# Row normalization moved to ScalarE as scale and shift, and router logits from 16-bit parts

## The edit

From batch 2 on the rows are normalized on ScalarE as `x * rs + sh` with `sh = -mean * rs`, where VectorE did `(x - mean) * rs`; ScalarE's step stands between its high part of kv-out and its second key part. VectorE makes the shift. The first router weight is stored twice side by side, so the hidden product fills 128 PSUM rows, two copies of the 64 hidden values. ScalarE writes the 16-bit high part of all 128 rows, VectorE overwrites rows 64 to 127 with the low part, and a logits matmul over 128 rows sums both parts at once; it is done for the high and for the low part of the second weight. The logits now wait for VectorE's low part (`r_lo`), where they waited for ScalarE's Relu (`r_d`).

```diff
 def norm(b, q):                                # ScalarE, new
+    act.wait_ge(sh_d, b - 1)
+    act.wait_ge(xlo_d, b)
+    for t in range(TB):
+        ins = A(xn[:, t, :], xs[:, q, t * C:(t + 1) * C], ACT.Identity, bias=sh[:, q, t:t + 1],
+                scale=rs[:, q, t:t + 1])
+    ins.then_inc(xn_d, 1)
 def router(b):                                 # ScalarE
-    A(rr[:, :], bank[N_B][0:HID, :], ACT.Relu, ...).then_inc(r_d, 1)
+    A(rr[:, :], bank[N_B][:, :], ACT.Relu, ...).then_inc(r_d, 1)
+    act.wait_ge(r_d, b + 1)
+    act.wait_ge(lg_ps, b)
+    A(rh, rr[:, :], ACT.Copy, scale=S_H).then_inc(r_hi, 1)
 def batch(b, q, g):                            # ScalarE
     kvo_hi(b)
+    norm(b + 2, q)
     k_part(b + 1, 1)
 def shift(b, q):                               # VectorE, new
+    V.scalar_tensor_tensor(out=sh[:, q, :], in0=mu[:, q, :], scalar=-1.0, in1=rs[:, q, :],
+                           op0=ALU.mult, op1=ALU.mult).then_inc(sh_d, 1)
 def router_lo(b):                              # VectorE, new
+    dve.wait_ge(r_hi, b + 1)
+    V.scalar_tensor_tensor(out=rh[HID:P, :], in0=rr[HID:P, :], scalar=S_H, in1=rh[HID:P, :],
+                           op0=ALU.mult, op1=ALU.subtract).then_inc(r_lo, 1)
 def batch(b, q, g):                            # VectorE
     scale(b + 2, q)
+    shift(b + 2, q)
+    router_lo(b + 1)
     k_part(b + 1, 0)
     kvo_lo(b)
-    norm(b + 2, q)
     k_part(b + 1, 1)
     logits(b + 1)
 ...
     scale(1, 1)                                # VectorE, ahead of the loop
+    dve.wait_ge(w2r_hi, 1)
+    V.scalar_tensor_tensor(out=Wr2[:, 1, :], in0=wr2s[:, :], scalar=S_W, in1=Wr2[:, 0, :],
+                           op0=ALU.mult, op1=ALU.subtract).then_inc(w2r_lo, 1)
+    router_lo(0)
     norm(1, 1)
 def router_logits(b):                          # TensorE
-    pe.wait_ge(r_d, b + 1)
+    pe.wait_ge(r_lo, b + 1)
     for t in range(TB):
-        ins = mm(bank[N_B][:, t * E:(t + 1) * E], rr[:, t * P:(t + 1) * P], wr2s[:, :], start=True, stop=True)
+        for m in range(2):
+            ins = mm(bank[N_B][:, t * E:(t + 1) * E], rh[:, t * P:(t + 1) * P], Wr2[:, m, :],
+                     start=(m == 0), stop=(m == 1))
     ins.then_inc(lg_ps, 1)
```

## The program it belongs to

```python
xn = (x - mean(x)) / sqrt(var(x) + 1e-5)             # per row
q, k, v = split(xn @ W_qkv.T);  q, k = relu(q) + 1e-6, relu(k) + 1e-6
kv = k.T @ v                                          # per batch of 512 rows
z  = 1 / (q @ k.sum(0) + 1e-6)
attn = (q @ kv) * z @ W_out.T + b_out
logits = relu(xn @ Wr1 + br1) @ Wr2 + br2             # 256 -> 64 -> 8 experts
gates, experts = top2(softmax(logits))                # two of 8 per row
out = x + attn + shared_mlp(xn) + sum(gate_e * mlp_e(xn))   # 256 -> 1024 -> 256, silu
```

## Baseline

| what | value |
|---|---|
| measured time, median of 3 | 718.84 us (716.58 to 720.08) |
| the profiled execution, and its span | 716.79 us, span 715.1 us |
| PE busy, ACT busy, DVE busy over the span | 97%, 56%, 52% |
| DVE busy, first seven of 40 slices | 60 to 80% |
| granted TensorE clock of the run | 0.994 |
| ACT activation of 128x256 f32 from PSUM (L684) | mean 472 ns |
| ACT copy of 128x512 f32 to 16 bits (L689) | mean 632 ns |
| DVE low part of 128x512 (L1065) | mean 690 ns |

### Its profile

The page is one execution under the profiler, slowest core; times in us unless marked ns, Lnnn a source line. Parts: engine busy times, 40 slices in busy tenths (PEclk is TensorE's granted clock), DMA queues, the critical chain, the costliest instruction groups (busy, mean ns, idle before and its releaser), DMA issues.

```text
span 715.1 us, 19902 instructions
## 1 busy us (share of the span) xinstructions
PE 690.4 (97%) x6436; PEld 599.0 (84%) x6437; DVE 372.8 (52%) x728; ACT 397.2 (56%) x823; POOL 211.6 (30%) x313
## 2 busy tenths in 40 slices
PE   7999999989987899999999999999999999999997
PEld 6777777779876788888888888888888888888886
DVE  6788887668999543323332332333233222237666
ACT  4777767577764464554554454455455445555442
POOL 3000000010000535445444444554545344121110
PEclk9999999999999999999999999999999999999999
DMA  8467765484455533223222222322332223248765
GB/s 270 149 228 234 251 216 202 167 269 133 153 180 176 160 86 77 77 66 81 73 70 80 77 74 73 81 73 66 81 80 68 61 54 76 79 126 300 223 203 175
DMA packets 75303, 95.96 MB, mean 134 GB/s; under 512 B 43936, under 2 KB 52256, under 8 KB 75136
## 3 DMA queue, kind: packets, MB, share of 16 engines
q1 hardware_dynamic: 62784, 55.57, 26.0%
q0 software_dynamic: 12480, 39.86, 17.7%
HBM read 57.91 MB, written 28.18 MB: 120 GB/s over the span
## 4 chain that ended last, share of the span: by engine, by line
PE 80%; DVE 10%; DMA 4%; ACT 3%; issue 2%; SPq 0%; POOL 0%; DVEq 0%; POOLq 0%; ACTq 0%
PE bank L1441 33%; PE bank L1406 31%; DMA weight_stage<-in_wts 3%; PE bank L1417 3%; PE bank L1294 2%; DVE expert_weights L774 2%; PE bank L1335 2%; PE bank L1312 2%; PE bank L1286 2%; ACT expert_weights L557 1%; PE bank L1274 1%; PE bank L1324 1%; PE bank L1280 1%; PE bank L1356 1%; PE bank L1266 1%
## 5 line engine op out<-in xcount | busy, mean ns | idle before, releaser
L1441 PE MATMUL bank<-expert_weights,hidden_parts 128*128 (+1 forms) x2472 | 278.9, 273 | 1.6 <-DVE hidden_parts L1065 1.5
L684 ACT ACTIVATE hidden<-bank,b_columns 128x256 f32<-128x256 f32 x384 | 160.4, 472 | 204.8 <-PE bank L1406 201.9
L1406 PE MATMUL bank<-tile_rows_T,expert_weights 128*128 128x256 f16 x2304 | 262.5, 274 | 5.9 <-DMA tile_rows_T<-tile_rows 3.1
L1441 PEld LDWEIGHTS bank<-expert_weights,hidden_parts 128*128 128x128 f16 x2472 | 240.6, 98 | 31.7 <-DVE hidden_parts L1065 1.8
L1406 PEld LDWEIGHTS bank<-tile_rows_T,expert_weights 128*128 (+1 forms) x2304 | 226.2, 98 | 34.0 <-issue 6.7
L1065 DVE SCALAR_TENSOR_TENSOR hidden_parts<-hidden,hidden_parts 128x512 f16<-128x512 f32 x192 | 127.4, 690 | 167.2 <-ACT hidden_parts L689 167.1
L689 ACT ACTIVATE hidden_parts<-hidden 128x512 f16<-128x512 f32 x192 | 115.8, 632 | 0.0
L495 POOL DMA_INDIRECT expert_out_scratch<-y_rows,scatter_rows x64 | 72.5, 1133 | 53.7 <-POOL scatter_rows L491 53.7
L479 POOL DMA_INDIRECT tile_rows<-rows_scratch,gather_rows x64 | 66.7, 1043 | 38.6 <-POOL gather_rows L474 27.0
L1087 DVE SCALAR_TENSOR_TENSOR y_rows<-bank,b_rows 128x512 f32<-128x512 f32 x32 | 22.1, 692 | 84.4 <-PE bank L1441 81.9
L557 ACT ACTIVATE expert_weights<-weight_stage 128x1024 f32 (+1 forms) x38 | 39.8, 1056 | 26.9 <-DMA weight_stage<-in_wts 17.1
(11 more groups left out here) (178 smaller groups left out, 513.7 us busy)
## 6 DMA issues: line engine op xcount, KB each, us to landing
weight_stage<-in_wts POOLq DMA_DIRECT2D x20, 512.0 KB, 5.1
weight_stage<-in_wts SPq DMA_DIRECT2D x16, 512.0 KB, 4.3
expert_weights<-in_x SPq DMA_DIRECT2D x15, 512.0 KB, 5.3
rows_scratch<-normed_parts SPq DMA_DIRECT2D x8, 512.0 KB, 2.9
rows_T_scratch<-normed_T SPq DMA_DIRECT2D x8, 512.0 KB, 6.3
base_scratch<-expert_weights SPq DMA_DIRECT2D x8, 512.0 KB, 4.5
tile_rows_T<-rows_T_scratch SPq DMA_DIRECT2D x16, 256.0 KB, 4.0
weight_stage<-base_scratch SPq DMA_DIRECT2D x16, 256.0 KB, 3.7
```

The lines of the kernel that those rows point to most:

```text
L684: ins = A(hb[:, k, i * TILE:(i + 1) * TILE], bank[UP_B[k]][:, i * TILE:(i + 1) * TILE], ACT.Silu, bias=b1s[:, ds(eb + (2 * k + i), 1)], sc ...
L1406: ins = mm(bank[UP_B[k]][:, i * TILE:(i + 1) * TILE], Wt[:, ds(e4 + c, 1), a, col:col + P].rearrange("p a n -> p (a n)"), xt[:, q, 2 * m + ...
L1441: ins = mm(bank[Y_B[q]][:, h * C:(h + 1) * C], hs[:, q, a, i, h * P:(h + 1) * P], Wt[:, ds(e4 + (2 + i // 4), 1), m, i % 4 * C:(i % 4 + 1) ...
```

## Timing with the edit

Run time stayed within half a per cent, up by 0.34%.

The changed kernel took 721.19 us (median of 20 runs, 717.47 to 725.17) and the kernel before, timed with it, 718.6 us (716.55 to 722.24). The ratio is 1.0034, 95% interval 1.0018 to 1.005: slower by 1.3 to 3.6 us, and inside the forecast range of 715.8 to 722.5.

What follows compares the result with a forecast made beforehand. The prediction took TensorE to bound the loop, with most of its gain turning into a new wait for VectorE. Loop +0.5, last batch -0.7 and opening +0.7 summed to +0.5, so 719.3 us, range 715.8 to 722.5.

Steps and rivals of the forecast that it cites:

- TensorE's own gain: Logits in the loop: eight 16-bit matmuls in place of eight float32 passes save TensorE about 0.72 us a batch.
- The new wait for kv-out parts: In the loop, VectorE's shift and low half add about 0.82 us ahead of the kv-out parts, against 0.73 us of slack.
- The size of the loss in the loop: Six looped batches were to cost +0.5 us instead of gaining 4.3 us.
- a circle of 15.76 us: Looped batches: the way through numerators, transposes, ScalarE's copies, statistics and back, as 15.67 - 0.73 + 0.82 us.
- The normalization on ScalarE: In the loop, ScalarE's added work delays later key parts and transposes' copies, giving 723.3 us; slower had chance 0.16.
- the likeliest case: Whole kernel: time within 0.5% of before, chance 0.64, with 719.3 us as the predicted time.
- The price of that step: On ScalarE in the loop: four normalizing activations at 472 ns each, beside an extra 632 ns copy.
- The loss put down for it: In the loop, ScalarE's later key parts and the transposes' copies pushed back by some 0.6 us a batch.
- The opening: First logits wait for the low half, until about 17.7 instead of 16.27: 1.4 us less 0.7 saved, +0.7 us.
- Batch 6, forecast at -0.7 us: Last batch, no normalization ahead and VectorE idle there: TensorE's 0.7 us saving comes through in full.

## Afterwards

### Why the prediction was right, and where its steps missed

The main cause of the measured outcome: the change took 0.88 us of work a batch off TensorE (batch 6, which has no rows to normalize behind it, fell from 14.78 to 13.90 us), but it brought two circles of dependences among the three engines, each of about 16.05 us, in place of a period of 15.78 us. A circle is a chain of steps that leads from one step to the same step one batch later; the period can't be shorter than the longest of them. Either added step alone, the low part on VectorE or the normalization on ScalarE, takes the whole gain and more, so that neither shows when the other is removed. In the times, the normalization on ScalarE alone is 1.6 us above the kernel before timed beside it, and the low part alone 1.3 us, which is not clear of noise (ratio 0.9999 to 1.0037). The periods of the looped batches, from TensorE's timelines:

| 16-bit logits with | normalization on ScalarE | normalization on VectorE |
|---|---|---|
| the low part of the hidden values on VectorE | 16.08 us (the change; 721.19 us, ratio 1.0034) | 16.02 us (719.26 us, ratio 1.0018) |
| the low part left out | 16.08 us (719.51 us, ratio 1.0022) | 15.40 us (715.55 us, ratio 0.9965) |

The period falls below the 15.78 us of before only where both steps are gone. The 15.40 us and the 16.02 us above it are one circle without and with the low part: it goes through VectorE's normalization and the second half of the transposes, where TensorE waits in both (2.6 us in six batches). The two circles of the changed kernel, as the timelines show them:

- Numerators of batch b, transposes, ScalarE's copies and query parts, VectorE's query parts, statistics and scale, then the shift and the low part of the hidden values, kv-out parts, numerators of batch b + 1. In the changed kernel TensorE waits on this one, 1.03 us a batch, and from numerators to numerators it takes 16.08 us (49.77 to 65.85).
- ScalarE's kv-out part, its normalization (2.08 us), the second key part, VectorE's key part and logits' eviction, the last numerator, transposes, ScalarE's copies and query parts, VectorE's statistics, ScalarE's square root, first key part and kv-out part again. With the low part left out TensorE waits 0.64 us a batch on this one, ahead of the last numerator. With half of the normalization gone too, the period fell from 16.08 to 15.22 us. In the changed kernel it is shorter than the first circle by about 0.1 us at most: the logits' eviction ends at 83.85, and the last six numerators are due at 83.96 (81.96, and 2.00 us for the 18 ahead of them).

Point by point:

- The time, forecast at 719.3 us within 715.8 to 722.5: 721.19 us, inside the range, and the forecast slight loss came. Its size was too small: +0.5 us was the sum, +2.6 us were measured, and only the width of the range covered that.
- TensorE's own gain, forecast at 0.72 us a batch, all of it in the logits: 0.88 us came, and that it was near is in part luck. From the logits to the next group it was 0.99 us before and is 0.40 us now, so they gave 0.59 us; 0.27 us had been put down for them. The other 0.29 us came from the groups beside them, which the sum had left out: the hidden product went from 1.42 to 1.29 us, the product ahead of the logits from 1.40 to 1.31. Batch 6 after the change:

```profile
128.77 0.35 PE L1316 MATMUL bank<-expert_weights 128*128 128x8 f16 x8
129.17 2.82 PE L1372 MATMUL bank<-kv_out_parts,q_parts 128*128 128x257 f16 x24
```

- The new wait for kv-out parts, and its cause: right. VectorE's added steps cost the forecast 0.82 us, the shift and the low part of the hidden values: from the start of the first query part to the end of the kv-out parts it took 7.83 us before (87.57 to 95.40) and 8.65 after (73.25 to 81.90).
- The size of the loss in the loop, forecast at 0.5 us for six batches by a circle of 15.76 us: wrong. The period is 16.08 us and the loss 0.33 + 1.50 = 1.83 us. The circle was taken as 15.67 - 0.73 us, and the two don't belong together. The 15.67 us run between two query products (68.08 and 83.75). The slack of 0.73 us is that of the numerators at 80.20, and these stand 15.89 us behind the numerators before them (64.31), as the batches of before alternate between about 15.67 and 15.9 us. So the way from numerators to the next kv-out parts took 15.89 - 0.73 = 15.16 us. The next batch agrees: its kv-out parts end at 95.40, 15.20 us behind the numerators at 80.20. With the added 0.82 us that makes 15.98 to 16.02 us, where 16.08 came. The rows of before:

```profile
64.31 2.82 PE L1335 MATMUL bank<-kv_out_parts,q_parts 128*128 128x257 f16 x24
95.87 2.82 PE L1335 MATMUL bank<-kv_out_parts,q_parts 128*128 128x257 f16 x24
```

```profile
94.65 0.75 DVE L858 SCALAR_TENSOR_TENSOR kv_out_parts<-bank,kv_out_parts 128x257 f16<-128x257 f32 x2
```

- The normalization on ScalarE was told only as the way in which the time could end at 723.3 us, and the likeliest case held it to be off the circle. That was the wrong step in kind. Moved alone, with the float32 logits kept, it made the kernel slower by 0.45% (720.84 us, ratio 1.0045) and stretched the period from 15.78 to 16.23 us. In the full change this circle is as long as the other, so leaving it out cost the forecast of the total next to nothing. That is luck: a kernel without the low part was as slow, with a period of 16.08 us.
- The price of that step was too low also where it was considered: 472 ns for each activation, 1.89 us for four, where 591 to 620 ns and 2.08 us for four were measured; VectorE did the same four in 1.37 us. The loss put down for it, 0.6 us a batch, was too high: moved alone it cost 0.45 us. By the Trainium skill, "ScalarE: Activation LUTs", section "What ACT_TABLE_LOAD costs", an activation with constant scale and bias takes 186 ns + 0.833 ns an element, each of the two as a per-row operand adds about 93 ns, and neighbours overlap by about 93 ns. For 256 elements with both per row that is an estimate of 585 ns, and of 2.06 us for four. The trace agrees to 1% for the four (2.08 us), and a single one was 1 to 6% longer.
- The opening, forecast at +0.7 us for the wait of the first logits: right. They started at 17.79, with 1.53 us of wait, and the product behind them 0.74 us later than before. The low part is the cause: without it that product stood 2.43 us behind the one ahead of the logits, against 3.22 us with it and 2.40 us before.
- Batch 6, forecast at -0.7 us: -0.88 us.

What stays open: opening, loop and batch 6 give +1.68 us, which lies inside the interval of the measured difference (1.3 to 3.6 us) but 0.9 us below its middle of 2.6 us. Whether the 0.9 us is real was not settled, and the profiles can't settle it. Between the start of batch 7's numerators and the first product of 71 columns behind the batches the changed kernel's profile loses 0.93 us more, but over the eight profiles that stretch took 55.8 to 58.8 us, in no order that follows the changes. Of the 5.2 us between the two spans an estimated 2.9 us go with the granted clock (0.990 against 0.994 of 720 us).

### What to carry to other kernels

In a software pipeline of engines with fixed orders, work taken off the busiest engine is worth only what the next longest circle of waits allows; measure every circle from one instance of a step to the next, over several iterations, and add the new steps to each before believing a gain. Idle time of an engine is no room for a step if what stands behind it in the order is awaited. When removing a suspect changes nothing, don't clear it before both suspects have been removed together: here taking either away gave 16.02 to 16.08 us, and both together 15.40. And take a slack and a period from the same step: a slack of 0.73 us set against another step's period of 15.67 us made this circle 0.22 us too short.

### What the runs showed of the hardware that was not expected

A scale-and-shift of 128x256 float32 with two per-row operands costs 591 to 620 ns on ScalarE and 403 to 414 ns on VectorE, where the same thing is a subtract-and-multiply; four in a row took 2.08 and 1.37 us. A float32 logits product over 64 rows and 8 columns stood in the trace as eight passes of about 0.125 us (0.99 us to the next group) for four matmuls. Eight 16-bit matmuls over 128 rows and 8 columns took 0.40 us to the next group, so the number of recorded passes did not change and each became about 2.5 times cheaper. With the hidden product widened from 64 to 128 weight columns, its six matmuls of 512 columns took 1.29 us to the next group instead of 1.42.
